# Graph layer with attention and experts: the edge stage with a 128-row first MLP layer, and the attribute products moved between engines

### What does this kernel compute?

```python
h = silu(edge_length_embedded @ W_mlp1 / sqrt(10))      # 10 -> 100
ew = h @ W_mlp2 / sqrt(100)                             # 100 -> 256
wa, wb, wc, wd = ew[:, :64], ew[:, 64:128], ew[:, 128:192], ew[:, 192:]
g0, g1 = f0[edge_src], f1[edge_src]                     # 64 scalars, 64 vectors of 3
y0, y1 = edge_attr[:, 0], edge_attr[:, 1:4]
m0a = wa * g0 * y0[:, None]
m0b = wb * einsum('eum,em->eu', g1, y1) / sqrt(3)
m1a = wc[:, :, None] * g0[:, :, None] * y1[:, None, :]
m1b = wd[:, :, None] * g1 * y0[:, None, None]
s_mid = segment_sum(concatenate([m0a, m0b], 1), edge_dst, N)
v_mid = segment_sum(concatenate([m1a, m1b], 1), edge_dst, N)
```

### What does the change do?

The first layer's operands become 128 rows high: the weights and the four edge operand buffers are set to zero once by GpSimd, and rows 0 to 29 are filled as before. ScalarE's twelve products per item each write two blocks instead of one: the gathered scalars, and one component of the gathered vectors, times the same attribute. VectorE's product of vectors and attributes goes away; it takes over half of the scaling of the one-hot (two of four chunks). Z and the vector products lie side by side in one buffer, and VectorE's order changes as shown.

```diff
@@ -105,7 +105,7 @@
 
     with ExitStack() as ctx:
         m = Mem(nc, ctx, "setup")
-        loaded, made, scaled = m.sem("loaded"), m.sem("made"), m.sem("scaled")
+        loaded, made, scaled, blank = m.sem("loaded"), m.sem("made"), m.sem("scaled"), m.sem("blank")
         w_hi, low_row, w_part = m.sb("w_hi", [3 * BAS, HID], f32r), m.sb("low_row", [3 * BAS, 1]), m.sb("w_part", [3 * BAS, HID])
         block = ctx.enter_context(nc.Block())
         loads = [(K.w_nodeA[:, :], A["w_nodeA"]), (K.w_nodeB[:, :], A["w_nodeB"]),
@@ -131,6 +131,7 @@
             g.memset(K.ones[:, :], 1.0).then_inc(made, 1)
             g.memset(K.zeros[:, :], 0.0).then_inc(made, 1)
             g.memset(K.minus_half[:, :], -0.5)
+            g.memset(K.w_e1s[:, :].bitcast(f32), 0.0).then_inc(blank, 1)
             g.memset(K.eps[:, :], EPS)
             pool.wait_ge(made, 2)
             g.affine_select(out=K.ident[:, :], in_=K.ones[:, :], compare_op=ALU.is_equal, fill=0.0, base=0,
@@ -164,7 +165,8 @@
             nc.vector.scalar_tensor_tensor(w_part[:, :], w_hi[:, :].bitcast(f32), low_row[:, :], K.w_e1[:, :], ALU.mult,
                                            ALU.add).then_inc(scaled, 1)
             dve.wait_ge(scaled, 3)
-            nc.vector.tensor_copy(K.w_e1s[:, :], w_part[:, :]).then_inc(scaled, 1)
+            dve.wait_ge(blank, 1)
+            nc.vector.tensor_copy(K.w_e1s[0:3 * BAS, :], w_part[:, :]).then_inc(scaled, 1)
 
 
 def items(nc, A, K):
@@ -572,21 +574,24 @@
         m = Mem(nc, ctx, "edges")
         four = lambda name, shape, dt=f32: [m.sb(f"{name}{k}", shape, dt) for k in range(4)]
         two = lambda name, shape, dt=f32: [m.sb(f"{name}{k}", shape, dt) for k in range(2)]
-        el, src, dst = four("el", [3 * BAS, GE], f32r), four("src", [P, GC], i32), four("dst", [P, GC], i32)
+        el, src, dst = four("el", [P, GE], f32r), four("src", [P, GC], i32), four("dst", [P, GC], i32)
         y = four("y", [P, GC, 4])
         rel, hT = two("rel", [P, GC]), two("hT", [HID, GE])
         hot, hot_y = two("hot", [P, GC, P]), two("hot_y", [P, GC, P])
         warm = m.sb("warm", [P, 1])
         room = K.x2[:, :, :].rearrange("p t d -> p (t d)")
         cut = lambda at, n: room[:, at * GC * D:(at + n) * GC * D].rearrange("p (c n) -> p c n", c=GC)
-        rows, Z, msg = [cut(k, 1) for k in range(4)], [cut(4 + k, 1) for k in range(2)], [cut(6 + 2 * k, 2) for k in range(2)]
-        dot3 = [cut(10 + k, 1)[:, :, 0:3 * MUL].rearrange("p c (i u) -> p c i u", i=3) for k in range(2)]
-        dot2 = [cut(10 + k, 1)[:, :, 3 * MUL:] for k in range(2)]
+        rows, msg = [cut(k, 1) for k in range(4)], [cut(4 + 2 * k, 2) for k in range(2)]
+        part = lambda at, w: room[:, at:at + GC * w].rearrange("p (c n) -> p c n", c=GC)
+        of_factors = [part((8 * D + k * 7 * MUL) * GC, 7 * MUL) for k in range(2)]
+        Z = [x[:, :, 0:D] for x in of_factors]
+        dot3 = [x[:, :, D:].rearrange("p c (i u) -> p c i u", i=3) for x in of_factors]
+        dot2 = [part((8 * D + 14 * MUL + k * MUL) * GC, MUL) for k in range(2)]
         ps_e = [m.ps(f"edge{k}", 2) for k in range(2)]
         ps_h, ps_s = ([m.ps(f"{x}{k}") for k in range(2)] for x in ("hidden", "sum"))
         loaded, gathered = ([m.sem(f"{x}{k}") for k in range(4)] for x in ("loaded", "gathered"))
-        c = {x: m.sem(x) for x in ("cleared", "messages", "flushed", "hidden", "act", "weights", "factors", "rel", "hot_y",
-                                   "dot3", "dot2", "dot", "hot", "summed", "passed")}
+        c = {x: m.sem(x) for x in ("blank", "cleared", "messages", "flushed", "hidden", "act", "weights", "factors", "rel", "hot_y",
+                                   "hot_y_rest", "dot2", "dot", "hot", "summed", "passed")}
         block = ctx.enter_context(nc.Block())
         LD = 16 * 6
 
@@ -604,6 +609,7 @@
 
                 for i, part in enumerate((K.el_hi_d, K.el_lo_d, K.el_hi_d)):
                     sp.dma_start(el[k][i * BAS:(i + 1) * BAS, :].bitcast(f32), one(part)).then_inc(loaded[k], 16)
+            sp.wait_ge(c["blank"], 4)
             steps(sp, NI, 4, 0, body)
 
         @block.gpsimd
@@ -616,6 +622,8 @@
                         out=rows[k][:, j, :], out_offset=None, in_=K.table_d.rearrange("t p d -> (t p) d"),
                         in_offset=bass.IndirectOffsetOnAxis(ap=src[k][:, j:j + 1], axis=0),
                         bounds_check=N_PAD - 1, oob_is_err=False).then_inc(gathered[k], 16)
+            for k in range(4):
+                nc.gpsimd.memset(el[k][:, :].bitcast(f32), 0.0).then_inc(c["blank"], 1)
             steps(pool, NI, 4, 0, body)
 
         @block.scalar
@@ -627,15 +635,17 @@
 
                 act.wait_ge(gathered[k], per(n, k, 64, 4))
                 act.wait_ge(c["messages"], n + 3)
+                blocks = lambda a: a.rearrange("p (b u) -> p b u", u=MUL)
                 for j in range(GC):
                     for i in range(3):
-                        x = nc.scalar.activation(Z[k % 2][:, j, MUL * (i + 1):MUL * (i + 2)], rows[k][:, j, 0:MUL],
+                        x = nc.scalar.activation(blocks(of_factors[k % 2][:, j, :])[:, i + 1:i + 5:3, :],
+                                                 blocks(rows[k][:, j, :])[:, 0:i + 2:i + 1, :],
                                                  ACT.Identity, scale=y[k][:, j, 1 + i:2 + i])
                 x.then_inc(c["factors"], 1)
 
                 act.wait_ge(c["hot"], n + 1)
                 act.wait_ge(c["flushed"], n + 1)
-                for j in range(GC):
+                for j in range(GC // 2):
                     x = nc.scalar.activation(hot_y[k % 2][:, j, :], hot[k % 2][:, j, :], ACT.Identity, scale=y[k][:, j, 0:1])
                 x.then_inc(c["hot_y"], 1)
             act.sem_inc(c["hot_y"], FREE)
@@ -667,20 +677,12 @@
                 v.tensor_scalar(rel[h][:, :], dst[k][:, :], K.item_base[:, bass.ds(n, 1)], None,
                                 ALU.subtract).then_inc(c["rel"], 1)
 
-                dve.wait_ge(gathered[k], per(n, k, 64, 4))
-                dve.wait_ge(c["dot"], n)
-                v.tensor_tensor(dot3[h][:, :, :, :], rows[k][:, :, MUL:D].rearrange("p c (i u) -> p c i u", i=3),
-                                y[k][:, :, 1:4].unsqueeze(3).to_broadcast([P, GC, 3, MUL]),
-                                ALU.mult).then_inc(c["dot3"], 1)
-
                 dve.wait_ge(c["rel"], n + 1)
                 dve.wait_ge(c["flushed"], n + 1)
                 v.tensor_tensor(hot[h][:, :, :], K.iota_f[:, :].unsqueeze(1).to_broadcast([P, GC, P]),
                                 rel[h][:, :].unsqueeze(2).to_broadcast([P, GC, P]), ALU.is_equal).then_inc(c["hot"], 1)
-                dve.wait_ge(c["dot3"], n + 1)
-                v.tensor_tensor(dot2[h][:, :, :], dot3[h][:, :, 0, :], dot3[h][:, :, 1, :],
-                                ALU.add).then_inc(c["dot2"], 1)
-
+
+                dve.wait_ge(gathered[k], per(n, k, 64, 4))
                 dve.wait_ge(c["weights"], n + 1)
                 w = ps_e[h][:, :].rearrange("p (c n) -> p c n", c=GC)
                 three = lambda a: a.rearrange("p c (i u) -> p c i u", i=3)
@@ -694,12 +696,17 @@
                     return v.tensor_tensor(three(msg[h][:, :, o * D + MUL:(o + 1) * D]), three(factor[:, :, MUL:D]),
                                            spread(w[:, :, o * P + MUL:(o + 1) * P]), ALU.mult)
                 scalars(0, rows[k])
-                dve.wait_ge(c["dot2"], n + 1)
-                dve.wait_ge(c["messages"], n + 3)
-                v.tensor_tensor(Z[h][:, :, 0:MUL], dot2[h][:, :, :], dot3[h][:, :, 2, :], ALU.add).then_inc(c["dot"], 1)
                 vectors(0, rows[k])
                 dve.wait_ge(c["factors"], n + 1)
+                v.tensor_tensor(dot2[h][:, :, :], dot3[h][:, :, 0, :], dot3[h][:, :, 1, :],
+                                ALU.add).then_inc(c["dot2"], 1)
                 vectors(1, Z[h])
+                dve.wait_ge(c["dot2"], n + 1)
+                v.tensor_tensor(Z[h][:, :, 0:MUL], dot2[h][:, :, :], dot3[h][:, :, 2, :], ALU.add).then_inc(c["dot"], 1)
+                dve.wait_ge(c["hot"], n + 1)
+                rest = slice(GC // 2, GC)
+                v.tensor_tensor(hot_y[h][:, rest, :], hot[h][:, rest, :],
+                                y[k][:, rest, 0:1].to_broadcast([P, GC - GC // 2, P]), ALU.mult).then_inc(c["hot_y_rest"], 1)
                 dve.wait_ge(c["dot"], n + 1)
                 scalars(1, Z[h]).then_inc(c["messages"], 1)
 
@@ -732,6 +739,7 @@
                 pe.wait_ge(c["flushed"], n + 1)
                 pe.wait_ge(c["messages"], n + 1 + FREE)
                 pe.wait_ge(c["hot_y"], n + 1 + FREE)
+                pe.wait_ge(c["hot_y_rest"], n + 1)
                 into = ps_s[k % 2][:, :].rearrange("p (g o u) -> p g o u", g=4, o=2)
                 for j in range(GC):
                     for o, rows_hot in ((0, hot_y), (1, hot)):
@@ -1377,7 +1385,7 @@
```

(2 more changed lines are left out.)

### What did one profiled run look like?

One profiled execution on the slowest core, in us unless ns is written; L12 is line 12 of the kernel. 1 busy time (PEld: TensorE's weight loads), 2 busy tenths in 40 slices (PEclk: granted clock), 3 DMA queues, 4 the chain that ended last, 5 costly groups with the idle time before them and its releaser, 6 DMA issues. The chain is left out here.

```text
span 4213.5 us, 84731 instructions
## 1 busy us (share of the span) xinstructions
PE 4026.7 (96%) x19450; PEld 3335.2 (79%) x19450; DVE 2988.6 (71%) x5419; ACT 2611.7 (62%) x8831; POOL 2601.5 (62%) x2378
## 2 busy tenths in 40 slices
PE   4999599999999999999999999999998689999999
PEld 2888488878888888878887888878798678888887
DVE  6666599999999999999999999999956811010010
ACT  1444488878887788878887788878723423333332
POOL 3444477777777777777777777777611334434433
PEclk8999799999999999999999999999998699999999
DMA  3333333333333333333333333333323146666665
GB/s 120 103 99 104 111 104 103 104 104 103 104 103 104 103 104 104 104 104 103 104 104 103 103 104 104 104 104 103 89 80 108 61 155 189 198 189 194 198 185 158
DMA packets 432355, 497.65 MB, mean 118 GB/s; under 512 B 253143, under 2 KB 343995, under 8 KB 417995
## 3 DMA queue, kind: packets, MB, share of 16 engines
q0 software_dynamic: 105984, 260.17, 21.9%
q1 hardware_dynamic: 326347, 237.18, 19.4%
HBM read 433.72 MB, written 63.33 MB: 118 GB/s over the span
## 5 line engine op out<-in xcount | busy, mean ns | idle before, releaser
L615 POOL DMA_INDIRECT k_x<-gather_table,edges_src x1760 | 1998.4, 1135 | 574.6 <-issue 474.7
L632 ACT ACTIVATE k_x<-k_x,edges_y 128x64 f32<-128x64 f32 x5280 | 1303.1, 336 | 4.6 <-DMA k_x<-gather_table,edges_src 4.6
L738 PE MATMUL edges_ps_sum<-k_x,edges_hot_y 128*128 128x256 f32 x3520 | 1094.1, 392 | 0.5 <-issue 0.5
L738 PE MATMUL edges_ps_sum<-k_x,edges_hot 128*128 128x256 f32 x3520 | 1048.0, 379 | 0.0
L639 ACT ACTIVATE edges_hot_y<-edges_hot,edges_y 128x128 f32<-128x128 f32 x1760 | 562.4, 390 | 507.0 <-DVE edges_hot L678 507.0
L727 PE MATMUL edges_ps_edge<-k_w_e,edges_hT 100*128 100x256 f32 x3520 | 836.4, 380 | 7.9 <-ACT edges_hT L625 7.9
L694 DVE TENSOR_TENSOR k_x<-k_x,edges_ps_edge 128x768 f32<-128x768 f32 x880 | 794.3, 941 | 0.0
L738 PEld LDWEIGHTS edges_ps_sum<-k_x,edges_hot_y 128*128 128x128 f32 x3520 | 633.3, 190 | 175.6 <-issue 107.1
L727 PEld LDWEIGHTS edges_ps_edge<-k_w_e,edges_hT 100*128 100x128 f32 x3520 | 670.5, 191 | 101.9 <-issue 7.6
L738 PEld LDWEIGHTS edges_ps_sum<-k_x,edges_hot 128*128 128x128 f32 x3520 | 669.7, 190 | 91.4
L1343 DVE TENSOR_TENSOR experts_raw<-experts_ps_y,experts_b 128x256 f32<-128x256 f32 x112 | 42.3, 419 | 727.1 <-PE experts_ps_y L1299 727.1
(11 more groups left out here) (233 smaller groups left out, 3976.1 us busy)
## 6 DMA issues: line engine op xcount, KB each, us to landing
experts_w<-in_w SPq DMA_DIRECT2D x112, 1024.0 KB
k_x<-gather_table,edges_src POOLq DMA_INDIRECT x1760
edges_el<-el_hi SPq DMA_DIRECT2D x880, 20.0 KB
edges_el<-el_lo SPq DMA_DIRECT2D x440, 20.0 KB
nodes_el<-in_el SPq DMA_DIRECT2D x46, 170.0 KB, 2.3
el_hi<-nodes_el_hi SPq DMA_DIRECT2D x46, 170.0 KB, 1.9
el_lo<-nodes_el_lo SPq DMA_DIRECT2D x46, 170.0 KB, 2.0
experts_b<-in_b SPq DMA_DIRECT2D x56, 128.0 KB
```

The lines of the kernel that those rows point to most:

```text
L615: nc.gpsimd.indirect_dma_start(out=rows[k][:, j, :], out_offset=None, in_=K.table_d.rearrange("t p d -> (t p) d"), in_offset=bass.Indirect ...
L632: x = nc.scalar.activation(Z[k % 2][:, j, MUL * (i + 1):MUL * (i + 2)], rows[k][:, j, 0:MUL], ACT.Identity, scale=y[k][:, j, 1 + i:2 + i])
L738: x = t.matmul(into[:, :, o, :], rows_hot[k % 2][:, j, :], msg[k % 2][:, j, o * D:(o + 1) * D], start=j == 0 and o == 0, stop=j == GC - 1, ...
```

### What were the times without the change?

| what | before |
|---|---|
| time, median of 3 (lowest to highest) | 4213.58 us (4213.45 to 4213.84) |
| profiled execution: its own time, its span | 4215.28 us, 4213.5 us |
| TensorE / VectorE / ScalarE / GpSimd busy over the span | 96% / 71% / 62% / 62% |
| from 400 to 3100 us, most of it the edge stage: TensorE / VectorE / ScalarE / GpSimd busy | 2650.89 / 2456.97 / 2084.27 / 2041.95 us of 2700 |
| granted TensorE clock in that stretch | 0.99 |
| DMA share in that stretch | 0.38 |

### What was expected?

TensorE was to set the edge stage's pace: 0.38 us less per item, times 440 items, is 167 us, giving 4046 us; GpSimd holding back a few hundredths of a microsecond per item made it 4060 us, range 4020 to 4145.

### Did it help?

New time over old: 0.968, so faster.

The changed kernel took 4074.28 us, median of 4 executions (4061.59 to 4110.78), against 4213.71 us before: a ratio of 0.968, 95% interval 0.962 to 0.975. The executions lie 49 us apart, where those of the kernel before lay within 5 us. The profiled one is the slowest: 4110.78 us, span 4109.0 us, of which the edge stage again has 440 items.

The account below looks back on a forecast made before the run.

Parts of the forecast that it names:

- TensorE's gaps come from the narrow shape: Edge stage, TensorE: the 30-row matmul causes both rhythm breaks; padding removes them, 0.38 us less per item, 167 us in all.
- VectorE must follow: VectorE, edge stage: loses the 0.953 us attribute product, gains about 0.42 us of scaling; 0.53 us less for a 0.38 us shorter period.
- GpSimd is the tight one: GpSimd, edge stage: four gathers take 5.2 us, one per item stretched; holds back a few hundredths of a microsecond per item.
- my reading: GpSimd: one gather per item is stretched, to 1.71 us, ending as VectorE turns from SBUF operands to one in PSUM.
- A second gather per item is stretched: Slower case: VectorE's three SBUF-only stretches add 0.4 us to 0.56; GpSimd needs 6.2 us per item, about 4390 us; slower 0.09.

### Why was the prediction right?

The main cause of the faster time is the padding. With the first layer's operands made 128 rows high and nothing else changed, the kernel took 4056.07 us instead of 4213.56; with all the rest of the change and 30-row operands it took 4215.26 us, no different from before. The move of the products and of half the one-hot scaling gave nothing and took back part of the gain: the eight executions of the whole change have a mean of 4086.6 us, some 30 us above the padding alone. The kernel before, timed beside each of these runs, took 4213.6 to 4215.4 us, so the chips that they ran on don't make the difference.

**TensorE's gaps come from the narrow shape: right, and nearly right in size.** The step was that TensorE sets the edge stage's period of 5.78 us, that two breaks in its rhythm of 0.216 us per weight load come from the 30-row matmul between 128-row ones, and that without them an item takes 25 x 0.216 = 5.40 us, 167 us less over 440 items. With the padding alone an item took 5.41 us, the time fell by 157.5 us, and the idle time before the first layer's load fell from 0.33 to 8.6/332 = 0.03 us. The first layer has the same 512 columns as before. Row heights other than 30, 100 and 128 were not tried. The Trainium skill's "TensorEngine Tiling (Array Packing)", under Key Properties, says that a change of tiling mode drains TensorE. The trace agrees as far as it goes: 0.33 us of idle time before the 30-row load, and no such gap beside the 100-row one. That a 30-row operand is such a change of mode is a reading that no run here shows.

One figure beside that sum was too large: I counted 0.19 us per item of idle time at the scaled one-hot's loads after the 30-row matmul. Their busy time is 497.3 us where the plain one-hot's is 525.9, because the first two overlap (0.30 us for a pair at 1508.40 us, where the other pairs take 0.41), so the net is (497.3 + 137.4 - 525.9 - 71.6)/346 = 0.11 us. The sum went by 25 equal loads and did not need it.

**"VectorE must follow", by losing its product: not needed.** I took the move as what lets VectorE keep a period 0.38 us shorter. With the product left on VectorE and the operands padded, it kept pace at 5.41 us per item, with 6.1 us of idle time before its accumulation in 1800 us. This line of the kernel before, from 600 to 2600 us, has the room for it:

```profile
L660 DVE TENSOR_TENSOR accumulators<-accumulators,edges_ps_sum 128x512 f32 x346 | 237.8, 687 | 125.3 <-PE edges_ps_sum L738 124.9 <-issue 0.4
```

That is 125.3/346 = 0.36 us of idle time per item, nearly all of the 0.37 that it needed. The move freed time on an engine that was about to be just busy enough. It also freed less than the 0.53 us that I reckoned: with the move alone VectorE's busy time fell from 1686.5 to 1575.6 us in 1800 us, 0.36 us per item.

**"GpSimd is the tight one": right, but larger than said.** I allowed a few hundredths of a microsecond per item above TensorE's beat, 14 us in all. The two profiled executions of the whole change show 5.54 and 5.50 us against 5.41, that is 0.13 and 0.09 us, 57 and 40 us over 440 items. With one gather of four replaced by a plain load from SyncE, ScalarE's wait for gathered rows went from 260.7 us to none in the same stretch, and the kernel took 4055.03 us (spread 3 us). So the gathers, not ScalarE's longer products, held the changed kernel.

The gathers' own rows give the size. An unstretched gather lasts 0.998 us and the next begins 0.305 us after it (medians), 5.21 us for four. The mean gather lasts 1.048 us with the padding alone, 1.080 and 1.067 us in the two executions of the whole change. The stretches are then 0.20, 0.33 and 0.28 us per item, and the sums 5.41, 5.54 and 5.49 us, against measured periods of 5.41, 5.54 and 5.50. With the padding alone GpSimd was thus just at TensorE's pace, and every further stretch lengthened the period. In the kernel before it was full as well (1.138 us, which gives 5.77), but it did not set the period there: with the move alone the mean fell to 1.080 us and the time stayed.

**What stretches a gather: my reading was off.** I saw a stretched gather end as VectorE turned from operands in SBUF, the on-chip memory of the item buffers, to one in PSUM, the memory that TensorE's results are in. It is the gather's beginning that counts. The timeline of the changed kernel (start us, us, engine, line, operation):

```profile
1506.77 0.69 DVE L682 TENSOR_TENSOR edges_hot<-k_iota_f,edges_rel 128x512 f32<-128x512 f32 x1
...
1506.99 1.34 POOL L621 DMA_INDIRECT k_x<-gather_table,edges_src  x1 [0.30 <-issue]
...
1507.37 0.42 DVE L692 TENSOR_TENSOR k_x<-k_x,edges_ps_edge 128x256 f32<-128x256 f32 x1
...
1508.57 0.42 DVE L701 TENSOR_TENSOR k_x<-k_x 128x256 f32<-128x256 f32 x1
...
1508.63 1.23 POOL L621 DMA_INDIRECT k_x<-gather_table,edges_src  x1 [0.30 <-issue]
...
1510.11 0.42 DVE L708 TENSOR_TENSOR edges_hot_y<-edges_hot,edges_y 128x256 f32<-128x256 f32 x1
1510.16 1.23 POOL L621 DMA_INDIRECT k_x<-gather_table,edges_src  x1 [0.30 <-issue]
...
1510.73 3.62 ACT L641 ACTIVATE k_x<-k_x,edges_y 128x128 f32<-128x128 f32 x12 [1.45 <-DMA k_x<-gather_table,edges_src]
...
1511.70 1.00 POOL L621 DMA_INDIRECT k_x<-gather_table,edges_src  x1 [0.30 <-issue]
...
1512.01 0.69 DVE L682 TENSOR_TENSOR edges_hot<-k_iota_f,edges_rel 128x512 f32<-128x512 f32 x1
...
1514.83 0.57 ACT L633 ACTIVATE edges_hT<-edges_ps_hidden 100x512 f32<-100x512 f32 x1
...
1515.52 1.59 PEld L734 LDWEIGHTS edges_ps_edge<-k_w_e,edges_hT 100*128 100x128 f32 x8 [0.50 <-issue]
```

The gather at 1506.99 begins inside the one-hot's building, which reads two SBUF operands and makes way for the next operation at 1507.37, 0.38 us later; it lasts 1.34 us instead of 1.00. Those at 1508.63 and 1510.16 begin 0.06 and 0.05 us into a sum and a scaling, both with SBUF operands alone, and last 1.23 us. The one at 1511.70 is under way when such an operation begins and lasts 1.00 us. The gather at 1506.99 is its item's fourth, and ScalarE waits 1.45 us for its rows before the products of 1510.73. They end late, the activation at 1514.83 starts after them, and TensorE's second layer, which needs its result, starts 0.50 us late. The gathers at 1508.63 and 1510.16 belong to the next item, before whose products ScalarE waits another 0.84 us.

In the kernel before it was the same, hidden behind TensorE's longer period:

```profile
1507.44 0.96 DVE L672 TENSOR_TENSOR k_x<-k_x,edges_y 128x768 f32<-128x768 f32 x1
1507.56 1.71 POOL L615 DMA_INDIRECT k_x<-gather_table,edges_src  x1 [0.30 <-issue]
1508.32 0.68 DVE L678 TENSOR_TENSOR edges_hot<-k_iota_f,edges_rel 128x512 f32<-128x512 f32 x1
```

The gather at 1507.56 began inside the attribute product, whose successor started 0.76 us later, and was stretched by 0.71 us. The same holds of all the others. In the seven profiled executions, from 600 to 2400 us, all 2182 gathers of more than 1.05 us began while a VectorE operation with both operands in SBUF was running, and none of the 4723 that began during one with an operand in PSUM was stretched. Of those that began inside an operation with both operands in SBUF, only some in its first 0.04 us or its last 0.18 us were not.

Cause and not coincidence: with the second operand of both sums and of the scaling read from PSUM, same sizes and four gathers, ScalarE's wait for rows fell from 260.7 to 33.5 us in 1800 us, the time to 4058.52 us and the spread to 6 us. The Trainium skill's "SBUF — State Buffer", under SBUF: two separate sides, describes a port pair that VectorE, with two SBUF inputs, and a GpSimd operation reading SBUF take from each other as an exclusive lock. The trace agrees for a gather that begins second. It does not show that section's other half, a VectorE operation that waits for a gather's end: of the 816 with both operands in SBUF that began while a gather was under way (the changed kernel's first profiled execution, 600 to 2400 us), none lasted more than 0.04 us longer than usual.

**"A second gather per item is stretched": it came, at a smaller price.** The slower end of 4390 us needed 1 us of stretches per item. The moved work leaves VectorE's operations with both operands in SBUF in three places, and of the items from 600 to 2400 us 106 of 324 in one execution and 64 of 328 in the other do have two stretched gathers, none three; with the padding alone every item has one. But a second stretch is short: all of an item's stretches together come to 0.33 and 0.28 us. Which gathers are hit depends on when they begin against VectorE's operations. That fits executions that differ by tens of microseconds (49 and 32 us), and the spread is gone with one gather less (3 us) and with the operands in PSUM (6 us); how the engines fell in the executions that were not profiled is not known.

The forecast of 4060 us lay 14 us below the first timing's median. The sum had the padding's gain 10 us too large and GpSimd's price too small (14 us, where 4074.28 and 4097.63 lie 18 and 42 us above the padding alone); the range had room for both. What stays open is how the price shares out between the move to ScalarE and the half scaling on VectorE; only both together were taken out.

### What carries over to other kernels?

Look for breaks in TensorE's steady rhythm around one matmul with few rows (30 here; 100 made none): zero-padding the operand, with the same columns, removed 0.37 us per item. Before moving work off an engine that looks nearly full, compute whether it can already keep the new pace (its period less its idle time), and ask which engine becomes the slowest then. When that is GpSimd issuing gathers, count VectorE's operations with two SBUF operands and where they fall, or let one of the operands be in PSUM.

### What did the runs show of the hardware?

In these traces a gather on GpSimd was stretched only if it began while a VectorE operation with both operands in SBUF was running (all 2182 stretched ones). It was then stretched by nearly the time until VectorE's next operation began: 0.23 us for 0.28 and 0.27 left, 0.34 for 0.38, 0.71 for 0.76. A gather already under way was not stretched by such an operation (1.00 us at 1511.70 us), and the operation did not wait for the gather either (at most 0.04 us, 816 cases). Operations of VectorE with one operand in PSUM stretched none of 4723. I had not expected that work of this kind in three places, even with less of it in all, would hit more gathers (1.32 and 1.17 per item, where the padding alone has 1.00) and make the time vary from one execution to the next.
